# Attention with the scores of two heads mixed with the key products of two others on four row tiles

## The chip, the cores and the metric

One core of a Trainium2 chip (trn2) runs the whole program. The metric is device time in microseconds of one execution; lower is better.

## The reference

```python
x = L0_attn_x                              # 32 sequences x 256 tokens x 128
qkv = x @ qkv_w.T + qkv_b                  # 16 heads of 8
att = jnp.einsum('bhqd,bhkd->bhqk', q, k) / np.sqrt(8)
att = softmax(where(causal, att, -inf))
x = layernorm(x + (att @ v) @ out_w.T + out_b)
...
x = layernorm(x + moe(x))                  # 8 experts of 352, the best 2 of each token
```

The change touches the attention alone. Routing and experts follow it on the same core.

## The kernel before

Attention is one program written out by hand for five engines, with semaphores between them. The work is a loop over 32 sequences `b`, each with 16 heads in four groups of four. The outer loop runs `b` from -3 to 33 and the inner one over steps `g` = 0 to 3. In step (b, g) every engine does a bit of several sequences, so the steps are a software pipeline.

What a head needs is computed twice. First come the **scores** of a group (`scores`, L541), queries by keys, into the tile `ps_s`: eight matmuls, four 256 wide and four 128 wide, each with 32 rows of contraction, head `j` on row tile `j` of TensorE (PE) and into its own PSUM bank. `causal` (L551) adds the mask to them through the identity, one bfloat16 matmul of 128 rows a head. VectorE (DVE) takes the row maximum of two heads at a time from them (`row_max`, L364). After the fourth group `make_parts` (L373) joins the maxima and splits them into two parts, PE turns them (`turn_shift`, L529), ScalarE (ACT) copies them out (`take_shift`, L275), and SyncE (SP) sends them by four DMAs into a row of `dense`, the operand with queries and keys.

A sequence or two later come the **key products** (`products`, L555): keys by queries, with that row as the shift, two heads at a time into `ps_st`, which has room for one such half alone. ACT takes the exponentials of a half (`exponentials`, L303), and only then may PE write the next half. GpSimd (POOL) clears what lies above the diagonal, and `weighted` (L570) multiplies with the values: 16 matmuls of 32 output rows a call, two calls for a pair of groups.

The scores run `LAG` = 6 groups ahead of the key products (`scores_at`). Where both exist, PE's order within a step is written in the loop at the end of its block: scores of all four heads, key products of heads 0 and 1, all four `causal` matmuls, in some steps other work, key products of heads 2 and 3, other work. The scores of the next step wait until both `row_max` of this one are done (L545), the key products wait for the exponentials of the half before (L559).

Other work, by step: g=0 `project` and `split_products` (queries and keys of a later sequence); g=1 `weighted` of the second pair; g=2 `turn_shift`, `turn_heads` and `values`; g=3 `weighted` of the first pair and `turn_mixed`. ACT takes each result out of PSUM between two exponentials (`take_split`, `take_out`, `take_heads`, `take_values`, `take_mixed`). DVE has besides the maxima `take_project` (g=0), `take_low` (g=1), `statistics` and `take_sums` (g=2), and one step of `choose`, the choice of the experts. Of `turn_heads`, the bank is free when `take_low` is done.

Of the kernel before, what the change touches and what calls it, by code (L numbers as in the profile page):

```python
# [6 lines left out]
F32 = mybir.dt.float32  # L7
# [21 lines left out]
ROW = D + TOPK  # L29
LAG = 6  # L30
LOW_STEP = 1
PAIRS = 2
V_AT = HEAD_DIM + 1
V_WIDE = V_AT + QUAD
# [4 lines left out]
def attention(nc, x, xt, wqkv, bqk, bv_columns, wo, wo_rows, bo, bo_columns, wg, cst, consts, kept, dense_rows):  # L39
# [11 lines left out]
    with ctx:  # L51
# [56 lines left out]
        xt_landed = [sem(f"xt_landed{i}") for i in range(XT_RING)]  # L108
        rows_written = [sem(f"rows_written{i}") for i in range(2)]
        dense_landed = [sem(f"dense_landed{i}") for i in range(DENSE_RING)]  # L110
        shift_landed = [sem(f"shift_landed{i}") for i in range(2)]

        split_made, high_ready, split_taken = map(sem, ("split_made", "high_ready", "split_taken"))
        s_done, max_done, joined, rounded, parts_ready, shift_turned, shift_taken = map(
# [42 lines left out]
        @block.sync  # L157
        def _(sp):
            for dst, src in ((wqkv_sb[:, 0:3 * D], wqkv), (bqk_sb[:], bqk)):
                sp.dma_start(dst, src).then_inc(first_loaded, 16)  # L160

            def load_xt(b):
                wait(sp, values_made, b - XT_RING)
                sp.dma_start(xt_sb[:, b % XT_RING, :], xt_v[b]).then_inc(xt_landed[b % XT_RING], 16)

            load_xt(0)
            load_xt(1)
            for dst, src in ((wg_sb[:], wg), (wo_rows_sb[:], wo_rows), (bo_columns_sb[:], bo_columns),
                             (bv_columns_sb[:], bv_columns), (wo_sb[:, 0:D], wo),
                             (bo_sb[:].rearrange("p k d -> p (k d)"), bo)):  # L170
                sp.dma_start(dst, src).then_inc(loaded, 16)
            load_xt(2)
            load_xt(3)

            for b in range(FIRST, LAST):
                if has(b + 4) and b >= 0:
                    load_xt(b + 4)
                if has(b + 3):
                    p = (b + 3) % DENSE_RING
                    wait(sp, split_taken, b + 3)  # L180
                    wait_landed(sp, dense_landed, b + 1, DENSE_LOADS)
                    sp.dma_start(dense_rows[(b + 3) % 2], split[:].rearrange("p s t -> p (s t)").bitcast(F32)).then_inc(
                        rows_written[(b + 3) % 2], 16)
                    wait(sp, st_done, b - 1, 2 * GROUPS, 2 * GROUPS - 1)
                    if b + 3 < DENSE_RING:
                        sp.wait_ge(q_cleared, b + 4)
                        sp.wait_ge(k_cleared, b + 4)
                    sp.dma_start(dense[SHIFT_ROW::SHIFT_STEP, p, :, 0, :].bitcast(F32),
                                 zeros[0:2 * GROUP, :].rearrange("r (g t) -> r g t", g=GROUPS)).then_inc(dense_landed[p], 16)
                if has(b):  # L190
                    wait(sp, xb_ready, b - 2)
                    sp.dma_start(x_sb[:, b % 2, :, :], x_v[b]).then_inc(x_landed[b % 2], 16)
                if has(b + 1):
                    wait(sp, shift_taken, b + 1)
                    for g in range(GROUPS):
                        sp.dma_start(dense[SHIFT_ROW::SHIFT_STEP, (b + 1) % DENSE_RING, g, 0, :].bitcast(F32),
                                     shift_t[2 * GROUP * g:2 * GROUP * (g + 1), :].bitcast(F32)).then_inc(
                            shift_landed[(b + 1) % 2], 16)
                if has(b + 3):
                    wait_landed(sp, rows_written, b + 3)  # L200
                    rows = dense_rows[(b + 3) % 2].rearrange("(i g) (s t) -> i g s t", g=GROUPS, t=L)
                    for r, s in ((1, Q_HIGH), (2, Q_LOW)):
                        sp.dma_start(dense[r::PARTS + 1, p, :, :, :].rearrange("i g s t -> i g (s t)").bitcast(F32),
                                     rows[:, :, s:s + 2, :].rearrange("i g s t -> i g (s t)")).then_inc(
                            dense_landed[p], 16)
                    for w, s in enumerate((Q_HIGH, K_HIGH)):
                        sp.dma_start(dense[0::PARTS + 1, p, :, w, :].bitcast(F32), rows[:, :, s, :]).then_inc(
                            dense_landed[p], 16)
        @block.gpsimd
        def _(pool):  # L210
            pool.memset(zeros[:], 0.0).then_inc(zeroed, 1)
# [44 lines left out]
        def _(act):  # L256
# [17 lines left out]

            def take_shift(b):  # L275
                wait(act, shift_turned, b)
                wait_landed(act, shift_landed, b - 1, GROUPS)
                act.activation(shift_t[:], ps_o[0:2 * HEADS, L:2 * L], ACT.Copy).then_inc(shift_taken, 1)

            def take_heads(b):  # L280
# [28 lines left out]
            for b in range(FIRST, LAST):  # L309
                for g in range(GROUPS):  # L310
                    if has(b):
                        exponentials(b, g, 0)
                    if g == 2 and has(b + 1):
                        take_shift(b + 1)
                    if g == 2 and has(b - 1):
                        take_heads(b - 1)
                    if has(b):
                        exponentials(b, g, 1)
                    if g == 0 and has(b + 3):
                        take_split(b + 3)  # L320
                    if g == 1 and has(b - 1):
# [9 lines left out]
        def _(dve):  # L331
# [32 lines left out]
            def row_max(b, h, half):  # L364
                dve.wait_ge(s_done, 2 * (GROUPS * b + h) + half + 1)
                if h == 0 and half == 0:
                    wait(dve, parts_ready, b - 1)
                j = 2 * half
# [81 lines left out]
            for b in range(FIRST, LAST):  # L450
                for g in range(GROUPS):
                    sb_, h = scores_at(b, g)
                    if g == 0 and has(b - 2):
                        take_project(b - 2)
                    if has(sb_):
                        row_max(sb_, h, 0)
                        row_max(sb_, h, 1)
                    if h == GROUPS - 1 and has(sb_):
                        make_parts(sb_)
                    if g == LOW_STEP and has(b + 3):  # L460
                        take_low(b + 3)
                    if g == 2 and has(b - 2):
                        statistics(b - 2)
                    c, steps = steps_at(b, g)
                    for step in steps:
                        choose(c, step)
                    if g == 2 and has(b - 1):
                        take_sums(b - 1)
                if b == FIRST:
                    router()  # L470

# [1 line left out]
        def _(pe):  # L473
# [64 lines left out]
            def scores(b, h, heads_of):  # L538
                if h == 0:
                    wait_landed(pe, dense_landed, b, DENSE_LOADS)  # L540
                if GROUPS * b + h:  # L541
                    pe.wait_ge(max_done, 2 * (GROUPS * b + h - 1) + heads_of[-1] // 2 + 1)
                p = b % DENSE_RING
                for k in range(BLOCKS - 1, -1, -1):
                    for j in heads_of:  # L545
# [5 lines left out]
            def causal(heads_of):  # L551
                for j in heads_of:
# [3 lines left out]
            def products(b, g, half):  # L556
                if g == 0 and half == 0:
                    wait_landed(pe, shift_landed, b, GROUPS)
# [3 lines left out]
                for k in range(BLOCKS):  # L562
# [5 lines left out]
                last.then_inc(st_done, 1)  # L568

            def weighted(b, m, side):  # L570
                if side == 0:
# [29 lines left out]

            for b in range(FIRST, LAST):
                for g in range(GROUPS):
                    sb_, h = scores_at(b, g)
                    if has(sb_) and not has(b):
                        for pair in ((0, 1), (2, 3)):
                            scores(sb_, h, pair)
                            causal(pair)
                    elif has(sb_):
                        scores(sb_, h, range(GROUP))  # L610
                    if has(b):
                        products(b, g, 0)
                    if g == 0 and has(b - 2):
                        project(b - 2)
                    if has(sb_) and has(b):
                        causal((0, 1))
                        causal((2, 3))
                    if g == 2 and has(b + 1):
                        turn_shift(b + 1)
                    if g == 1 and has(b - 1):  # L620
                        weighted(b - 1, 1, 0)
                    if g == 2 and has(b - 1):
                        turn_heads(b - 1)
                    if g == 3 and has(b):
                        weighted(b, 0, 0)
                    if has(b):
                        products(b, g, 1)
                    if g == 0 and has(b + 3):
                        split_products(b + 3)
                    if g == 1 and has(b - 1):  # L630
# [733 lines left out]
```

## Time and profile before

| | us |
|---|---|
| runs | 1022.11, 1029.50, 1030.66; median 1029.5 |
| the profiled execution | 1025.41 |
| its span in the trace | 1023.7 |
| attention | from 0 to about 470 |
| routing, experts and the last sums | from about 470 to 1023.7 |

The span is the time from the first to the last instruction that the profiler saw; the execution's own time is 1.7 us longer. Matmuls are pipelined: the length of one is longer than the distance to the next, so what a group of matmuls costs is read from its start to the start of the group behind it. PEld is the load of the stationary operand, which runs beside the matmuls.

### The profile page before, as it was taken

What the parts mean: (1) busy time and instruction counts of PE and PEld (TensorE: products, weight loads), DVE (VectorE), ACT (ScalarE), POOL (GpSimd) and SP (SyncE); (2) the same over time, 40 slices, a digit from 0 to 9 for tenths busy, and PEclk for the clock granted to TensorE, in tenths of its full rate; (3) what the DMA queues carried; (4) which work ended last, traced back from release to release, by engine and by line L of the source; (5) the groups of instructions that cost most, each with busy time, mean ns of one, the idle gap of its engine ahead of it and who ended that gap; (6) DMA issues with size and microseconds to landing.
All of it is one profiled execution on the core that took longest, in us unless ns stands there. A gap on an engine that the chain in (4) does not pass through costs nothing. (4 is left out here: it accounts for less than half of the span.)

```text
span 1023.7 us, 22290 instructions
## 1 busy us (share of the span) xinstructions
PE 828.0 (81%) x7658; PEld 628.2 (61%) x7658; DVE 592.0 (58%) x1478; ACT 490.1 (48%) x1150; POOL 551.0 (54%) x719
## 2 busy tenths in 40 slices
PE   5999999999999999998244977778777786878866
PEld 3566666666666666665123877777667776868822
DVE  4667777876777777772793444443444444444536
ACT  1366676676776666666572223222222222322337
POOL 5145555555555555555304565666666666566543
PEclk9999999999999999997676998799999898998979
DMA  5233433333433333320491111111111111111168
GB/s 162 92 113 115 130 126 107 120 124 108 130 127 106 120 118 114 125 72 8 169 165 37 37 44 41 42 46 42 45 43 43 42 46 42 39 42 45 40 224 277
DMA packets 71595, 93.96 MB, mean 92 GB/s; under 512 B 10336, under 2 KB 50016, under 8 KB 71232
## 3 DMA queue, kind: packets, MB, share of 16 engines
q1 hardware_dynamic: 62640, 74.21, 23.2%
q0 software_dynamic: 8704, 17.98, 6.7%
q8 instruction: 66, 1.08, 0.4%
q14 instruction: 41, 0.34, 0.1%
q10 hardware_dynamic: 144, 0.35, 0.1%
HBM read 56.26 MB, written 34.14 MB: 88 GB/s over the span
## 5 line engine op out<-in xcount | busy, mean ns | idle before, releaser
L235 POOL TENSOR_SCALAR_AFFINE_SELECT probs<-probs 128x512 f32<-128x512 f32 x256 | 162.4, 634 | 211.7 <-ACT probs L306 211.6
L306 ACT ACTIVATE probs<-ps_st 128x768 f32<-128x768 f32 x256 | 207.7, 811 | 120.9 <-PE ps_st L566 118.3
L369 DVE TENSOR_REDUCE neg_max<-ps_s 128x6 f32<-128x768 f32 x256 | 232.4, 947 | 55.7 <-PE ps_s L553 55.2
L1105 ACT ACTIVATE act_a<-ps_a 128x352 f32<-128x352 f32 x136 | 63.6, 467 | 302.9 <-remote 159.3
L1086 POOL DMA_INDIRECT picked_rows<-rows_out,pairs x136 | 134.0, 986 | 126.3 <-ACT rows_out L1109 100.9
L1079 POOL DMA_INDIRECT xg<-x_rows,pairs x136 | 131.6, 968 | 79.8 <-issue 40.8
L1143 DVE TENSOR_TENSOR x_low<-ps_xy,x_high 128x128 fp32r<-128x128 f32 x136 | 39.2, 288 | 195.5 <-ACT x_high L1113 101.2
L1214 PE MATMUL ps_xy<-w_sb,h_t 128*128 (+1 forms) x816 | 126.2, 295 | 0.9 <-ACT rows_out L1109 0.9
L1214 PEld LDWEIGHTS ps_xy<-w_sb,h_t 128*128 128x128 f32 (+1 forms) x816 | 117.1, 207 | 6.9 <-issue 6.6
L566 PE MATMUL ps_st<-dense 32*128 32x256 f32 (+1 forms) x1024 | 111.0, 295 | 6.7 <-DMA dense<-shift_t 4.0
L583 PE MATMUL ps_o<-probs,v_ext 128*32 128x256 f32 (+1 forms) x2048 | 113.1, 340 | 0.0
L1196 PE MATMUL ps_a<-w_high,x_high 128*128 x136 | 60.1, 442 | 53.5 <-issue 37.8
L1151 DVE TENSOR_TENSOR h<-act_a,ps_b 128x352 f32<-128x352 f32 x136 | 70.3, 517 | 53.5 <-remote 44.7
L566 PEld LDWEIGHTS ps_st<-dense 32*128 32x128 f32 x1024 | 79.0, 191 | 36.1 <-issue 18.1
L1196 PE MATMUL ps_b<-w_high,x_high 128*128 x136 | 60.3, 443 | 34.3 <-issue 22.4
L553 PE MATMUL ps_s<-mask_bf,ident_bf 128*128 128x256 bf16 x512 | 83.6, 286 | 0.0
L548 PE MATMUL ps_s<-dense 32*128 32x256 f32 (+1 forms) x1024 | 64.4, 311 | 20.4 <-DVE neg_max L369 17.4
L583 PEld LDWEIGHTS ps_o<-probs,v_ext 128*32 128x32 f32 x2048 | 54.4, 111 | 41.8 <-issue 15.3
L548 PEld LDWEIGHTS ps_s<-dense 32*128 32x128 f32 x1024 | 43.9, 193 | 53.3 <-DVE neg_max L369 30.6
L1157 DVE COPY h_t<-ps_h 128x384 f32<-128x384 f32 x136 | 74.9, 551 | 0.4 <-PE ps_h L1228 0.4
L1228 PE MATMUL ps_h<-cst,h 128*128 128x128 f32 x408 | 71.5, 287 | 0.0
L1196 PEld LDWEIGHTS ps_a<-w_high,x_high 128*128 128x128 f32 x136 | 28.1, 207 | 63.9 <-issue 63.8
(182 smaller groups left out, 1418.7 us busy)
## 6 DMA issues: line engine op xcount, KB each, us to landing
dense_rows<-split SPq DMA_DIRECT2D x32, 512.0 KB, 2.7
dense<-dense_rows SPq DMA_DIRECT2D x64, 256.0 KB
dense<-dense_rows SPq DMA_DIRECT2D x64, 128.0 KB
pick<-picked_rows SPq DMA_DIRECT2D x16, 512.0 KB, 5.1
x_rows<-y_all SPq DMA_DIRECT2D x8, 520.0 KB, 8.2
xt_sb<-xt SPq DMA_DIRECT2D x32, 128.0 KB, 3.1
x_sb<-x SPq DMA_DIRECT2D x32, 128.0 KB, 2.4
out<-normal SPq DMA_DIRECT2D x16, 256.0 KB
```

The lines of the kernel that those rows point to most:

```text
L235: last = pool.affine_select(out=part, in_=part, compare_op=ALU.is_ge, fill=0.0, base=0, pattern=[[0, 2 * BLOCKS], [1, P]], channel_multipl ...
L306: act.activation(probs[:, g, 2 * half:2 * half + 2, 0:L + P], ps_st[:, :, 0:L + P], ACT.Exp, scale=float(HEAD_DIM) ** -0.5).then_inc(exp_d ...
L369: v.tensor_reduce(out=neg_max[:, h * GROUP + j:h * GROUP + j + 2, :], in_=ps_s[:, j:j + 2, 0:L + P].rearrange("p b (c t) -> p b c t", t=P) ...
L548: mm(out, dense[rows, p, h, 0, k * P:(k + 1) * P], dense[rows, p, h, 1, 0:(k + 1) * P], start=k == 1, stop=False)
L553: last = mm(ps_s[:, j, P:L + P], ident_bf[:], mask_bf[:], start=False, stop=True)
L566: last = mm(out, dense[rows, p, g, 1, k * P:(k + 1) * P], dense[rows, p, g, 0, k * P:L], start=True, stop=True)
L583: last = mm(ps_o[QUAD * j:QUAD * (j + 1), k * P:L], v_ext[:, b % 2, k, g * GROUP + j, at:at + QUAD], probs[:, g, j, 0:L] if k == 0 else pr ...
L1079: pool.indirect_dma_start(out=xg[:, s % ROWS_IN, :], out_offset=None, in_=x1_rows, in_offset=bass.IndirectOffsetOnAxis(ap=pairs[:, s, 0:1] ...
L1086: pool.indirect_dma_start(out=out_rows, out_offset=bass.IndirectOffsetOnAxis(ap=pairs[:, i, 1:2], axis=0), in_=rows_out[:, i % ROWS_OUT, : ...
L1157: v.tensor_copy(h_t[:, turn % TURNED_RING, :], ps_h[:, turn % 2, 0:len(CHUNKS) * P]).then_inc(h_taken, 1)
L1196: last = mm(out, x_part[:, i % X_RING, :], w_part[:, cols], start=j == 0, stop=j == PARTS - 1)
L1214: last = mm(y_rows_at(i), h_t[0:rows, old % TURNED_RING, c:c + P], w2[0:rows, bass.ds(expert[old] * D + j * EXPERTS * D, D)], start=(j == ...
```

## The change

Four things change, all in the attention:

- **PE** mixes per half of a step: the scores of two heads and the key products of two others go as one set of eight matmuls on the four row tiles. The first set has the scores of heads 2 and 3 with the key products of heads 0 and 1, the second one the others (`CAUSAL_ORDER`). Each set has its own wait for one `row_max` and for the exponentials, and its own `causal` of two heads behind it. The other work lies where it lay, except `turn_shift`, which goes behind the second set.
- **DVE** takes the maximum of heads 2 and 3 first; `take_low` (g=1) and `statistics` (now g=3) lie between the two `row_max` of a step, and `make_parts` and `take_sums` behind the second.
- **ACT** does `take_shift` behind the second exponentials of g=2.
- **SP** sends the shift of groups 0 and 1 where it sent all four, that of groups 2 and 3 after the rows of a later sequence. Each group has its own semaphores, and the key products of a group wait for their own shift.

```diff
+CAUSAL_ORDER = ((2, 3), (0, 1))
@@ sync
                     wait(sp, shift_taken, b + 1)
-                    for g in range(GROUPS):
-                        sp.dma_start(dense[SHIFT_ROW::SHIFT_STEP, (b + 1) % DENSE_RING, g, 0, :].bitcast(F32),
...
+                    send_shift(b + 1, 0)
+                    send_shift(b + 1, 1)
...
+                if has(b + 1):
+                    send_shift(b + 1, 2)
+                    send_shift(b + 1, 3)
@@ scalar
                     if has(b):
                         exponentials(b, g, 0)
-                    if g == 2 and has(b + 1):
-                        take_shift(b + 1)
                     if g == 2 and has(b - 1):
                         take_heads(b - 1)
                     if has(b):
                         exponentials(b, g, 1)
+                    if g == 2 and has(b + 1):
+                        take_shift(b + 1)
@@ vector
                     if has(sb_):
                         row_max(sb_, h, 0)
+                    if g == LOW_STEP and has(b + 3):
+                        take_low(b + 3)
+                    if g == 3 and has(b - 2):
+                        statistics(b - 2)
+                    if has(sb_):
                         row_max(sb_, h, 1)
                     if h == GROUPS - 1 and has(sb_):
                         make_parts(sb_)
-                    if g == LOW_STEP and has(b + 3):
-                        take_low(b + 3)
-                    if g == 2 and has(b - 2):
-                        statistics(b - 2)
+                    if g == 2 and has(b - 1):
+                        take_sums(b - 1)
                     c, steps = steps_at(b, g)
                     for step in steps:
                         choose(c, step)
-                    if g == 2 and has(b - 1):
-                        take_sums(b - 1)
@@ tensor
+            def score_products(b, h, pos):
+                if h == 0 and pos == 0:
+                    wait_landed(pe, dense_landed, b, DENSE_LOADS)
                 if GROUPS * b + h:
-                    pe.wait_ge(max_done, 2 * (GROUPS * b + h - 1) + heads_of[-1] // 2 + 1)
+                    pe.wait_ge(max_done, 2 * (GROUPS * b + h - 1) + pos + 1)
...
+            def products(b, g, pos):
+                sb_, h = scores_at(b, g)
+                scored = score_products(sb_, h, pos) if has(sb_) else None
+                keyed = key_products(b, g, pos) if has(b) else None
+                for turn in range(2):
+                    if scored:
+                        scored(1 - turn)
+                    if keyed:
+                        keyed(turn)
...
-                    elif has(sb_):
-                        scores(sb_, h, range(GROUP))
-                    if has(b):
-                        products(b, g, 0)
+                    products(b, g, 0)
                     if g == 0 and has(b - 2):
                         project(b - 2)
-                    if has(sb_) and has(b):
-                        causal((0, 1))
-                        causal((2, 3))
-                    if g == 2 and has(b + 1):
-                        turn_shift(b + 1)
+                    if scored:
+                        causal(0)
                     if g == 1 and has(b - 1):
                         weighted(b - 1, 1, 0)
                     if g == 2 and has(b - 1):
                         turn_heads(b - 1)
                     if g == 3 and has(b):
                         weighted(b, 0, 0)
-                    if has(b):
-                        products(b, g, 1)
+                    products(b, g, 1)
+                    if scored:
+                        causal(1)
+                    if g == 2 and has(b + 1):
+                        turn_shift(b + 1)
```

On PE, in the middle of the attention, this stands before in a step g=1 (L548 scores, L566 key products, L553 `causal`, L583 `weighted`):

```order
L548 MATMUL ps_s<-dense 128x256 [waits max_done]
L548 MATMUL ps_s<-dense 128x256 x3
L548 MATMUL ps_s<-dense 128x128 x4
L566 MATMUL ps_st<-dense 128x256 [waits exp_done]
L566 MATMUL ps_st<-dense 128x256
L566 MATMUL ps_st<-dense 128x128 x2
L553 MATMUL ps_s<-mask_bf,ident_bf 128x256 x4
L583 MATMUL ps_o<-probs,v_ext 32x256 [waits masked,out_t_ready]
```

And this stands there now (L558 scores, L578 key products, L564 `causal`, L607 `weighted`):

```order
L558 MATMUL ps_s<-dense 128x256 [waits exp_done,shift_landed1_1,max_done]
L558 MATMUL ps_s<-dense 128x256
L578 MATMUL ps_st<-dense 128x256 x2
L558 MATMUL ps_s<-dense 128x128 x2
L578 MATMUL ps_st<-dense 128x128 x2
L564 MATMUL ps_s<-mask_bf,ident_bf 128x256 x2
L607 MATMUL ps_o<-probs,v_ext 32x256 [waits masked,out_t_ready]
L607 MATMUL ps_o<-probs,v_ext 32x256 x3
L607 MATMUL ps_o<-probs,v_ext 32x128 x4
L558 MATMUL ps_s<-dense 128x256 [waits exp_done,max_done]
```

The key products moved in between the scores, and the wait for the exponentials now stands ahead of the scores too. The eight scores of a step became twice four, each with one `row_max` to wait for, and two of the four `causal` matmuls moved behind the second set.

On DVE, in steps g=1 and g=2, before (L369 `row_max`, L375 to L381 `make_parts`, L360 `take_low`, L397 and L401 `statistics`, L407 `take_sums`):

```order
L375 TENSOR_TENSOR neg_max<-neg_max 128x16 [waits max_done]
L379 CAST parts<-neg_max 128x32 [waits shift_turned,joined]
L381 TENSOR_TENSOR parts<-neg_max,parts 128x32 [waits rounded]
L360 SCALAR_TENSOR_TENSOR split<-ps_m,bqk_sb,split 128x256 [waits rows_written1,high_ready]
L360 SCALAR_TENSOR_TENSOR split<-ps_m,bqk_sb,split 128x256
L369 TENSOR_REDUCE neg_max<-ps_s 128x6 [waits parts_ready,s_done]
L369 TENSOR_REDUCE neg_max<-ps_s 128x6 [waits s_done]
L397 BN_STATS stats<-y 128x6 [waits y_ready]
```

And now (L377 `row_max`, L368 `take_low`, L383 to L389 `make_parts`, L415 `take_sums`):

```order
L368 SCALAR_TENSOR_TENSOR split<-ps_m,bqk_sb,split 128x256 [waits rows_written1,high_ready]
L368 SCALAR_TENSOR_TENSOR split<-ps_m,bqk_sb,split 128x256
L377 TENSOR_REDUCE neg_max<-ps_s 128x6 [waits s_done]
L383 TENSOR_TENSOR neg_max<-neg_max 128x16 [waits max_done]
L387 CAST parts<-neg_max 128x32 [waits shift_turned,joined]
L389 TENSOR_TENSOR parts<-neg_max,parts 128x32 [waits rounded]
L377 TENSOR_REDUCE neg_max<-ps_s 128x6 [waits parts_ready,s_done]
L377 TENSOR_REDUCE neg_max<-ps_s 128x6 [waits s_done]
L415 RECIPROCAL rsum<-raw 128x32 [waits heads_ready,heads_taken]
```

`take_low` moved ahead of the second `row_max` and of `make_parts`, and `statistics` out of g=2.

## Rows read from the trace of the kernel before

**Rows 1.** Busy us (instructions) of PE, PEld, DVE, ACT, POOL; PEclk, DMA, GB/s; mid-attention.

```profile
80.00:400.00 320.00, 297.26 (x3755) 201.20 (x3754) 240.45 (x481) 221.38 (x414) 175.27 (x298) 1.00 0.37 120
```

**Rows 2.** Who waited, 80 to 400 us: in total, times, longest.

```profile
PE ps_s L548 <- DVE neg_max L369: 10.5, 23, 0.5
PE ps_st L566 <- DMA dense<-shift_t: 2.5, 5, 0.8
```

**Rows 3.** Timeline of PE, a step g=1: start, length, work.

```profile
209.23 0.45 PE L548 MATMUL ps_s<-dense 32*128 32x256 f32 x8 [0.46 <-DVE neg_max L369]
209.51 0.40 PE L566 MATMUL ps_st<-dense 32*128 32x256 f32 x4
209.84 0.61 PE L553 MATMUL ps_s<-mask_bf,ident_bf 128*128 128x256 bf16 x4
210.38 0.86 PE L583 MATMUL ps_o<-probs,v_ext 128*32 128x256 f32 x16
211.17 0.44 PE L566 MATMUL ps_st<-dense 32*128 32x256 f32 x4
211.54 0.86 PE L583 MATMUL ps_o<-probs,v_ext 128*32 128x256 f32 x16
212.33 0.45 PE L548 MATMUL ps_s<-dense 32*128 32x256 f32 x8
```

**Rows 4.** Timeline of PE, on through steps g=2, 3 and 0.

```profile
212.94 0.61 PE L553 MATMUL ps_s<-mask_bf,ident_bf 128*128 128x256 bf16 x4
213.39 0.38 PE L534 MATMUL ps_o<-cst,parts 128*32 128x128 f32 x2
214.05 0.66 PE L512 MATMUL ps_m<-cst,out_t 128*128 128x128 f32 x4 [0.28 <-DVE split L360]
214.63 0.44 PE L566 MATMUL ps_st<-dense 32*128 32x256 f32 x4
215.20 0.73 PE L502 MATMUL ps_m<-wqkv_sb,xt_sb 128*128 128x136 f32 x4
215.86 0.45 PE L548 MATMUL ps_s<-dense 32*128 32x256 f32 x8
...
218.96 0.44 PE L520 MATMUL ps_m<-cst,heads 128*128 128x128 f32 x2
219.32 0.45 PE L548 MATMUL ps_s<-dense 32*128 32x256 f32 x8
...
219.96 0.70 PE L527 MATMUL ps_m<-wo_sb,heads_t 128*128 128x136 f32 x4
220.50 0.60 PE L553 MATMUL ps_s<-mask_bf,ident_bf 128*128 128x256 bf16 x4
...
221.40 1.13 PE L495 MATMUL ps_m<-xt_sb,wqkv_sb 128*128 128x256 f32 x4
222.99 0.45 PE L548 MATMUL ps_s<-dense 32*128 32x256 f32 x8 [0.46 <-DVE neg_max L369]
```

**Rows 5.** Timeline of ACT, the same stretch.

```profile
211.65 0.81 ACT L306 ACTIVATE probs<-ps_st 128x768 f32<-128x768 f32 x1 [0.90 <-PE ps_st L566]
...
220.04 0.81 ACT L306 ACTIVATE probs<-ps_st 128x768 f32<-128x768 f32 x1 [0.23 <-PE ps_st L566]
...
222.57 0.84 ACT L266 ACTIVATE split<-ps_m,bqk_sb 128x256 fp32r<-128x256 f32 x2 [0.24 <-PE ps_m L495]
```

**Rows 6.** Timeline of DVE, the same stretch.

```profile
210.27 1.82 DVE L369 TENSOR_REDUCE neg_max<-ps_s 128x6 f32<-128x768 f32 x2 [1.09 <-PE ps_s L553]
...
221.04 0.16 DVE L391 TENSOR_TENSOR choice<-ps_m,choice 128x16 f32<-128x16 f32 x1
```

**Rows 7.** PE's timeline late in attention, and a window there (columns as rows 1).

```profile
447.31 0.69 PE L548 MATMUL ps_s<-dense 32*128 32x256 f32 x8 [1.52 <-DVE neg_max L369]
...
451.92 0.46 PE L548 MATMUL ps_s<-dense 32*128 32x256 f32 x8
...
448.00:450.00 2.00, 2.00 (x18) 1.06 (x20) 1.00 (x2) 0.81 (x1) 0.64 (x1) 0.50 0.00 0
```

More of the change, by code:

```diff
@@ L110, in attention @@
         dense_landed = [sem(f"dense_landed{i}") for i in range(DENSE_RING)]
-        shift_landed = [sem(f"shift_landed{i}") for i in range(2)]
+        shift_landed = [[sem(f"shift_landed{i}_{g}") for i in range(2)] for g in range(GROUPS)]
         split_made, high_ready, split_taken = map(sem, ("split_made", "high_ready", "split_taken"))
@@ L164, in load_xt, with send_shift @@
                 sp.dma_start(xt_sb[:, b % XT_RING, :], xt_v[b]).then_inc(xt_landed[b % XT_RING], 16)
+            def send_shift(b, g):
+                sp.dma_start(dense[SHIFT_ROW::SHIFT_STEP, b % DENSE_RING, g, 0, :].bitcast(F32),
+                             shift_t[2 * GROUP * g:2 * GROUP * (g + 1), :].bitcast(F32)).then_inc(
+                    shift_landed[g][b % 2], 16)
             load_xt(0)
@@ L194, in _ @@
                     wait(sp, shift_taken, b + 1)
-                    for g in range(GROUPS):
-                        sp.dma_start(dense[SHIFT_ROW::SHIFT_STEP, (b + 1) % DENSE_RING, g, 0, :].bitcast(F32),
-                                     shift_t[2 * GROUP * g:2 * GROUP * (g + 1), :].bitcast(F32)).then_inc(
-                            shift_landed[(b + 1) % 2], 16)
+                    send_shift(b + 1, 0)
+                    send_shift(b + 1, 1)
                 if has(b + 3):
@@ L276, in take_shift @@
                 wait(act, shift_turned, b)
-                wait_landed(act, shift_landed, b - 1, GROUPS)
+                for g in range(GROUPS):
+                    wait_landed(act, shift_landed[g], b - 1)
                 act.activation(shift_t[:], ps_o[0:2 * HEADS, L:2 * L], ACT.Copy).then_inc(shift_taken, 1)
@@ L367, in row_max @@
                     wait(dve, parts_ready, b - 1)
-                j = 2 * half
+                j = CAUSAL_ORDER[half][0]
                 v.tensor_reduce(out=neg_max[:, h * GROUP + j:h * GROUP + j + 2, :],
@@ L536, in turn_shift, with of_block @@
                 last.then_inc(shift_turned, 1)
-            def scores(b, h, heads_of):
-                if h == 0:
+            def score_products(b, h, pos):
+                if h == 0 and pos == 0:
                     wait_landed(pe, dense_landed, b, DENSE_LOADS)
                 if GROUPS * b + h:
-                    pe.wait_ge(max_done, 2 * (GROUPS * b + h - 1) + heads_of[-1] // 2 + 1)
+                    pe.wait_ge(max_done, 2 * (GROUPS * b + h - 1) + pos + 1)
                 p = b % DENSE_RING
-                for k in range(BLOCKS - 1, -1, -1):
-                    for j in heads_of:
+                def of_block(k):
+                    for j in CAUSAL_ORDER[pos]:
                         rows = slice(QUAD * j, QUAD * (j + 1))
@@ L549, in scores, with causal, key_products @@
                            start=k == 1, stop=False)
-            def causal(heads_of):
-                for j in heads_of:
+                return of_block
+            def causal(pos):
+                for j in CAUSAL_ORDER[pos]:
                     last = mm(ps_s[:, j, P:L + P], ident_bf[:], mask_bf[:], start=False, stop=True)
                 last.then_inc(s_done, 1)
-            def products(b, g, half):
-                if g == 0 and half == 0:
-                    wait_landed(pe, shift_landed, b, GROUPS)
+            def key_products(b, g, half):
+                if half == 0:
+                    wait_landed(pe, shift_landed[g], b)
                 if 2 * (GROUPS * b + g) + half:
@@ L561, in products, with of_block @@
                 p = b % DENSE_RING
-                for k in range(BLOCKS):
+                def of_block(k):
                     for c in range(2):
@@ L567, in products @@
                                   start=True, stop=True)
-                last.then_inc(st_done, 1)
+                    if k == 1:
+                        last.then_inc(st_done, 1)
+                return of_block
+            def products(b, g, pos):
[7 more added lines that the diff above has]
+                        keyed(turn)
             def weighted(b, m, side):
@@ L603, in _ @@
                 for g in range(GROUPS):
[L604 to L608, printed above, removed]
-                    elif has(sb_):
-                        scores(sb_, h, range(GROUP))
-                    if has(b):
-                        products(b, g, 0)
+                    scored = has(scores_at(b, g)[0])
+                    products(b, g, 0)
                     if g == 0 and has(b - 2):
                         project(b - 2)
-                    if has(sb_) and has(b):
-                        causal((0, 1))
-                        causal((2, 3))
-                    if g == 2 and has(b + 1):
-                        turn_shift(b + 1)
+                    if scored:
+                        causal(0)
                     if g == 1 and has(b - 1):
```

## The prediction

> **What bounds the kernel now.** I read the busy times of the middle of the attention first, then the waits, then one period on the timeline.
>
> From 80 to 400 us PE is busy 297 us of 320, DVE 240, ACT 221, POOL 175, and the granted clock is 1.00, its higher level of 2.4 GHz [rows 1]. PE is the engine to look at, but it waits as well. In this stretch the scores waited 23 times for `row_max`, once a sequence, 10.5 us in all [rows 2]; so a period, one sequence, is 320 / 23 = 13.91 us. An undisturbed one is 13.76 us, from 209.23 to 222.99 [rows 3, 4]. The difference, 0.15, is mostly the late shift DMAs (some late in the PE rows, 2.5 us / 23 = 0.11) [rows 2].
>
> The timeline gives each piece of PE's work from start to next start [rows 3, 4]:
>
> - scores of four heads 0.28 (209.23 to 209.51), key products of two heads behind them 0.33, key products alone 0.37 (211.17 to 211.54);
> - four `causal` 0.54 ahead of `weighted` (209.84 to 210.38), 0.45 ahead of `turn_shift` (212.94 to 213.39);
> - a call of `weighted` 0.79, `turn_shift` 0.66 - 0.28 of waiting = 0.38, `turn_heads` 0.58, `values` 0.66, `turn_mixed` 0.36 (218.96 to 219.32), `project` 0.54;
> - `split_products` 1.13, less about 0.08 in which the next group starts before the last matmul ends (`turn_heads`: 0.66 long, next start after 0.58) = 1.05.
>
> So a step g=1 is 0.28 + 0.33 + 0.54 + 0.79 + 0.37 + 0.79 = 3.10, the distance from 209.23 to 212.33: no wait in it. g=0 has 0.46 of waiting for `row_max` behind `split_products`, g=2 has 0.28 for `take_low` and 0.20 between the second key products and `values` (214.63 to 215.20 is 0.57, not 0.37). The period is about 12.8 of PE work and 0.94 of waiting.
>
> **The change, part by part: PE's work.** Two row tiles with key products take 0.37, four with scores no longer, so a tile's stream sets the time. A mixed set should therefore cost what key products alone cost, 0.37; I take 0.38. Two sets replace 0.28 + 0.33 + 0.37 = 0.98 by 0.76 a step. `causal` comes in two pairs: 0.11 a matmul (0.45 / 4), and 0.10 once where `weighted` or a set follows (0.54 - 4 x 0.11), so a pair is 0.32 there and 0.22 ahead of other work.
>
> - g=0: 0.38 + 0.54 + 0.32 + 0.38 + 0.22 + 1.05 = 2.89
> - g=1: 2 x (0.38 + 0.32 + 0.79) = 2.98
> - g=2: 0.38 + 0.22 + 0.58 + 0.38 + 0.22 + 0.38 + 0.66 = 2.82
> - g=3: 2.98 + 0.36 = 3.34
>
> Together 12.03, some 0.75 less than before. The gain is smaller than 4 x 0.22 because `causal` now pays its 0.10 twice in a step.
>
> The row on which that 0.10 rests is the pair 0.54 and 0.45: PE loses 0.10 between `causal` and the 32-column tiles of `weighted`, and nothing between `causal` and `turn_shift` [rows 3, 4]. The Trainium skill (TensorEngine Tiling (Array Packing), Key Properties) says that changing the tiling mode drains the engine. I count 21 changes a period before and 23 after; the two more would be 0.2 a period, 6 us in all, and the sum above holds them. Without them the sum would come out 6 us lower. The trace agrees where `weighted` follows and not where `turn_shift` does.
>
> **The waits that go.** The scores' wait of 0.46: in g=0 the first `row_max` starts when `take_project` is done, 221.04 + 0.16 - 219.96 = 1.24 after `project`, and takes 1.82 / 2 = 0.91 [rows 4, 6], so the next first set may start 2.15 after `project`. PE gets there after 0.54 + 0.32 + 0.38 + 0.22 + 1.05 = 2.51. Before, both maxima had to be done, 1.24 + 1.82 = 3.06, and 222.99 is 3.03 behind 219.96. In the other steps `row_max` starts 0.43 after `causal` (209.84 to 210.27), and a half has a whole half step of cover. The 0.28 for `take_low` goes, since it no longer lies behind the second `row_max` and `make_parts`. The 0.15 of late shift DMAs goes: the first group's shift is alone ahead of the first set, and the last two groups are needed two and three steps later, so their place behind four other DMAs on SP is covered. If it were not, each late landing would cost PE up to the 0.8 of the longest wait [rows 2].
>
> **The waits that come.** The wait for the exponentials now holds the scores too. From a half's key products to the next half: 0.48 until ACT starts (211.17 to 211.65), 0.81, and the way back to PE [rows 3, 5]. That way is not shown clean: exponentials that start at 220.04 end at 220.85, and key products started 0.37 before 221.40, at 221.03, so it is at most 0.18; it is not below zero. I take 0.06, near the answer of `row_max` to PE, where the 3.06 and 3.03 above leave next to nothing, and keep 0.18 as the upper end. A half then needs at least 1.35. PE's half steps with `weighted` take 0.38 + 0.32 + 0.79 = 1.49, so they are covered by 0.14. Three places are not:
>
> - g=0: `project` needs `heads_t`, 1.00 after `turn_mixed` (218.96 to 219.96); PE arrives after 0.36 + 0.38 = 0.74. With 0.06 of that 1.00 taken as slack: 0.20.
> - g=1, second set: ACT does `take_split` from 222.57 - 221.40 = 1.17 after `split_products` for 0.84 [rows 4, 5], then the exponentials for 0.81, then 0.06: 2.85 or so. PE arrives after 1.05 + 1.49 = 2.54: 0.30.
> - g=2, second set: 0.48 + 0.81 + 0.06 = 1.35 against 0.38 + 0.22 + 0.58 = 1.18 on PE: 0.20 with a little for `take_out` ahead of it on ACT.
>
> What is queued behind these waits on PE is the set, its `causal` and all later work; DVE then starts its maximum later by as much, within its cover. In g=3 `take_values` ends 1.3 after `values`; exponentials and 0.06 make 2.17, against 0.66 + 1.49 = 2.15 on PE: nothing. `take_shift` lies behind the second exponentials of g=2, where ACT is idle until `values` is done, and `turn_shift` ahead of `values`: the shift leaves some 3 us before the first set that needs it.
>
> DVE's work is 240.45 / 23 = 10.45 a period, ACT's 221.38 / 23 = 9.63 [rows 1]: both below the period that follows.
>
> **The sum.** 12.03 + 0.20 + 0.30 + 0.20 = 12.73 a period, against 13.91: 1.18 less. Both kinds of products exist together in 122 steps, 30.5 periods: 36 us. The profiled execution took 1025.4, so 989; the median of the runs shown is 4 us above it, which the forecast leaves out. The part behind the attention is untouched.
>
> **Rivals.**
>
> *PE's work alone.* If ACT's chain hides (all three waits gone), the period is 12.03: 1025.4 - 30.5 x 1.88 = 968. Against it: each of the three is worked out from durations that repeat from period to period.
>
> *ACT's answers are slower.* With 0.18 for the way back, 0.12 more at the two exponential waits and some 0.04 at the halves with 0.14 of cover, and with `project` at its full 0.26, the period is about 13.1; with 0.1 more on several sets, for the three or four semaphores that each now waits for, 13.4: 1000 to 1010. For it: every wait now stands ahead of eight matmuls instead of four.
>
> *No gain.* Either the sets don't mix, and cost the 0.28 + 0.33 = 0.61 of before (8 x 0.23 = 1.84 more, 13.9 of PE work), or ACT's other work (`take_split` 0.84, two `take_out`, `heads_t` and the others, 3.3 in all) all falls between exponentials and the next set: 8 x 1.35 + 3.3 = 14.1. That is 13.9 to 14.1 a period, 1025 to 1031. Against the first: the scores already run on four tiles in 0.28. Against the second: PE's other work gives ACT 0.54 a half for it. A rule of the Trainium skill (TensorEngine Tiling (Array Packing), PSUM Bottleneck) points this way: tiling speeds up TensorE but not the emptying of PSUM. The three waits above agree with it in part.
>
> *Slower: the clock falls.* At 445.8 to 447.3 PE waited 1.52 us for `row_max`; in the window behind it the granted clock is 0.50, the lower level of 1.2 GHz, and the step from 447.31 to 451.92 took 4.61 instead of 3.10 [rows 7]: 1.5 a fall. If PE's new waits in g=1 and g=2 bring one fall in each period, it costs more than the 1.18 gained: 14.25 a period, 1036. It decides from 0.8 falls a period on. Against it: with 0.94 of waiting a period the clock was at 1.00 throughout 80 to 400, and the new waits are shorter, 0.70 in all.
>
> **How the numbers follow.** The forecast has 0.60 (its own range 979 to 998), slower answers 0.18 (1000 to 1010), PE's work alone 0.08 (968), no gain 0.08 (1025 to 1031), the clock 0.06 (1036). The range takes the first three: 968 to 1012, with 2 beyond the upper one, which leaves out 0.14. A measurement here can tell about 1% from no change. Faster by over 1%: 0.86; within 1%: 0.08; slower: 0.06.
>
> **What would show it.** In the profile after: sets on PE that take 0.37 to 0.39; no wait of scores for `row_max`; waits of sets for the exponentials, once in g=1 and once in g=2, and one of `project` for `heads_t`; a period near 12.7; a granted clock of 1.00 from 80 to 370. A set of over 0.5, a wait for the exponentials at all eight sets, or a clock below 1.00 would make it wrong.

## The result, and the profile after

| | before | after |
|---|---|---|
| median of 10 runs each, side by side | 1026.06 | 982.65 |
| lowest to highest | 1015.49 to 1032.13 | 977.59 to 986.91 |
| the profiled execution, its span | 1025.41, 1023.7 | 984.16, 982.4 |

The ratio is 0.9594 (95% interval 0.9552 to 0.9637): faster by 4%. The attention gives all of it: ACT's first activation of the routing starts at 457.7 us instead of 499.1, 41.4 earlier, and from there to the end of the span it is 524.7 against 524.6. (ACT's last work of the attention before ends at 491.6, not at about 470.) Of e2 and e7 below, some runs are over 1.5% slower than the fastest; the times and ratios given there leave them out, while the trace of e2 is one of theirs, of 1029.09 us.

Busy time in the middle of the attention after, columns as in [rows 1], and who waited on PE there (in total, times, longest):

```profile
80.00:370.00 290.00, 276.62 (x3781) 176.33 (x3774) 238.69 (x484) 215.21 (x414) 177.30 (x300) 1.00 0.41 132
```

```profile
PE ps_s L558 <- DVE neg_max L377: 5.4, 24, 0.2
PE ps_m L536 <- ACT heads_t L309: 4.3, 23, 0.2
PE ps_s L558 <- ACT probs L314: 3.8, 23, 0.2
```

A period is 290 / 23 = 12.61, against 13.91 [rows 1, 2]. The granted clock stays at 1.00, its higher level. The waits for `take_low` and for shift DMAs are gone; three waits that the profile counts at about 0.2 each are left. One period on the timeline of PE after, to set against [rows 3, 4] (L558 scores, L578 key products, L564 `causal`, L607 `weighted`):

```profile
200.96 0.39 PE L558 MATMUL ps_s<-dense 32*128 32x256 f32 x2
...
201.59 0.70 PE L536 MATMUL ps_m<-wo_sb,heads_t 128*128 128x136 f32 x4 [0.19 <-ACT heads_t L309]
202.13 0.38 PE L564 MATMUL ps_s<-mask_bf,ident_bf 128*128 128x256 bf16 x2
202.44 0.38 PE L558 MATMUL ps_s<-dense 32*128 32x256 f32 x2
...
202.82 0.39 PE L564 MATMUL ps_s<-mask_bf,ident_bf 128*128 128x256 bf16 x2
203.05 1.03 PE L504 MATMUL ps_m<-xt_sb,wqkv_sb 128*128 128x256 f32 x4
204.01 0.38 PE L558 MATMUL ps_s<-dense 32*128 32x256 f32 x2
204.02 0.39 PE L578 MATMUL ps_st<-dense 32*128 32x256 f32 x2
204.23 0.22 PE L558 MATMUL ps_s<-dense 32*128 32x128 f32 x2
204.24 0.22 PE L578 MATMUL ps_st<-dense 32*128 32x128 f32 x2
204.40 0.39 PE L564 MATMUL ps_s<-mask_bf,ident_bf 128*128 128x256 bf16 x2
204.72 0.86 PE L607 MATMUL ps_o<-probs,v_ext 128*32 128x256 f32 x16
205.80 0.38 PE L558 MATMUL ps_s<-dense 32*128 32x256 f32 x2 [0.23 <-DVE neg_max L377]
...
207.29 0.38 PE L558 MATMUL ps_s<-dense 32*128 32x256 f32 x2
...
207.68 0.39 PE L564 MATMUL ps_s<-mask_bf,ident_bf 128*128 128x256 bf16 x2
207.96 0.63 PE L521 MATMUL ps_m<-cst,out_t 128*128 128x128 f32 x4
208.75 0.38 PE L558 MATMUL ps_s<-dense 32*128 32x256 f32 x2 [0.16 <-ACT probs L314]
...
209.13 0.39 PE L564 MATMUL ps_s<-mask_bf,ident_bf 128*128 128x256 bf16 x2
209.36 0.38 PE L543 MATMUL ps_o<-cst,parts 128*32 128x128 f32 x2
209.58 0.63 PE L511 MATMUL ps_m<-wqkv_sb,xt_sb 128*128 128x136 f32 x4
210.20 0.38 PE L558 MATMUL ps_s<-dense 32*128 32x256 f32 x2
...
213.55 0.39 PE L558 MATMUL ps_s<-dense 32*128 32x256 f32 x2
```

A set takes 0.38 to 0.39 (202.44 to 202.82, 204.01 to 204.40). The steps are 3.05, 3.28, 2.91 and 3.35 (from 200.96 to 204.01, 207.29, 210.20 and 213.55): 12.59 in all, and most periods have this length to 0.02.

The wait in g=1 is put down to `row_max`. The maximum that this set needs is the second of g=0, and ACT's timeline beside DVE's shows which came last:

```profile
202.75 1.81 DVE L377 TENSOR_REDUCE neg_max<-ps_s 128x6 f32<-128x768 f32 x2
```

```profile
204.12 0.84 ACT L273 ACTIVATE split<-ps_m,bqk_sb 128x256 fp32r<-128x256 f32 x2 [0.37 <-PE ps_m L504]
204.85 0.81 ACT L314 ACTIVATE probs<-ps_st 128x768 f32<-128x768 f32 x1
...
207.43 0.39 ACT L280 ACTIVATE out_t<-ps_o 128x256 f32<-128x256 f32 x1 [0.32 <-PE ps_o L607]
207.79 0.81 ACT L314 ACTIVATE probs<-ps_st 128x768 f32<-128x768 f32 x1
```

The maximum was done at 204.56, the exponentials behind `take_split` at 205.66, and the set starts at 205.80. So it is the exponentials that it waits for; in g=2 they end at 208.60, and the set starts at 208.75.

A fourth wait does not show in the list. `turn_heads` starts 0.28 behind its `causal` pair (207.68 to 207.96), where `turn_shift` starts 0.23 behind one, and 0.14 after `take_out` (L280) ends at 207.82: some 0.05 of waiting. The list counts idle time from the modelled end of the matmul ahead, which lies behind the point where the next one could start.

### The profile page after: what moved, and what is told of

Same layout as the page of the kernel before. It is cut to its first block and busy times, and to the rows that moved or that the text cites. A ratio compares the mean times of both kernels' runs of the same rounds, so it can differ in the third digit from the quotient of the medians.

```text
span 982.4 us, 22539 instructions
## 1 busy us (share of the span) xinstructions
PE 802.5 (82%) x7658; PEld 597.4 (61%) x7658; DVE 586.8 (60%) x1478; ACT 481.0 (49%) x1150; POOL 552.5 (56%) x719
## 5 line engine op out<-in xcount | busy, mean ns | idle before, releaser
L377 DVE TENSOR_REDUCE neg_max<-ps_s 128x6 f32<-128x768 f32 x256 | 241.2, 952 | 37.4 <-PE ps_s L564 31.6
L558 PE MATMUL ps_s<-dense 32*128 32x256 f32 (+1 forms) x1024 | 118.1, 307 | 18.1 <-ACT probs L314 8.8
L558 PEld LDWEIGHTS ps_s<-dense 32*128 32x128 f32 x1024 | 82.5, 192 | 77.2 <-issue 49.8
L578 PE MATMUL ps_st<-dense 32*128 32x256 f32 (+1 forms) x1024 | 116.7, 306 | 3.2 <-ACT probs L314 2.4
L607 PE MATMUL ps_o<-probs,v_ext 128*32 128x256 f32 (+1 forms) x2048 | 113.5, 341 | 0.0
L564 PE MATMUL ps_s<-mask_bf,ident_bf 128*128 128x256 bf16 x512 | 104.2, 287 | 0.0
L607 PEld LDWEIGHTS ps_o<-probs,v_ext 128*32 128x32 f32 x2048 | 54.8, 111 | 50.1 <-issue 22.4
L578 PEld LDWEIGHTS ps_st<-dense 32*128 32x128 f32 x1024 | 78.5, 189 | 6.3 <-issue 4.0
```

Source lines behind the costliest of these rows:

```text
L607: last = mm(ps_o[QUAD * j:QUAD * (j + 1), k * P:L], v_ext[:, b % 2, k, g * GROUP + j, at:at + QUAD], probs[:, g, j, 0:L] if k == 0 else pr ...
```

## The experiments

"Before" and "after" are the two kernels above; times and ratios are against runs of before on the same chip. The period of an experiment is read from the starts of the first exponentials of successive sequences in its trace.

**e1: the sets not mixed.** Is it the order within a set that lets four row tiles work at once?

```diff
-                for turn in range(2):
-                    if scored:
-                        scored(1 - turn)
-                    if keyed:
-                        keyed(turn)
+                if scored:
+                    scored(1)
+                    scored(0)
+                if keyed:
+                    keyed(0)
+                    keyed(1)
```

> The changed kernel with the sets not mixed: in each half the four score matmuls of two heads go first, then the four key products of two heads; all waits, and the order on every other engine, stay. Theory (the gain is PE's stream: four row tiles at once): a half costs 0.28 to 0.37 for the scores and 0.33 for the key products instead of 0.38, so 0.23 to 0.32 more eight times a period, 1.8 to 2.6 us, of which the 0.6 of waits left in the changed kernel's period absorb a part: a period of 13.8 to 14.6 instead of 12.6, 1020 to 1045 us. Rival (the gain is in the waits that became shorter, by halves and by order): a period of at most 12.9, 983 to 992 us.

989.62 us, ratio 0.9605 (0.9535 to 0.9675); the period is 12.65, 0.06 more than after. The theory as it stood fell. One set of e1 on PE, which stands in the program as two 256-wide scores, two 128-wide scores, two 256-wide and two 128-wide key products:

```profile
205.54 0.38 PE L558 MATMUL ps_s<-dense 32*128 32x256 f32 x2
205.55 0.38 PE L578 MATMUL ps_st<-dense 32*128 32x256 f32 x2
205.76 0.22 PE L558 MATMUL ps_s<-dense 32*128 32x128 f32 x2
205.78 0.22 PE L578 MATMUL ps_st<-dense 32*128 32x128 f32 x2
205.93 0.39 PE L564 MATMUL ps_s<-mask_bf,ident_bf 128*128 128x256 bf16 x2
```

The wide key products start 0.01 behind the wide scores and 0.21 ahead of the narrow scores, which come before them in the program: by these records, what waits for its own row tile does not hold up what goes to another. The set takes 0.39 all the same. So e1 does not say that four tiles are worth nothing; it still has four. e7 asks that.

**e7: both kinds of a set on the same two row tiles.**

```diff
-CAUSAL_ORDER = ((2, 3), (0, 1))
+CAUSAL_ORDER = ((0, 1), (2, 3))
```

> The changed kernel with the scores of heads 0 and 1 in the set with the key products of heads 0 and 1, so that a set has its eight matmuls on two row tiles instead of four; all else stays. Theory (after e1: the order within a set is nothing, but four tiles must have work in it): a set takes 0.65 to 0.70 instead of 0.38, 2.2 to 2.6 a period, less up to 0.6 of waits that it covers: 14.2 to 15.2 a period, 1035 to 1065 us. Rival (two halves with two waits are the gain, tiles are not): at most 12.9 a period, below 995 us.

1046.59 us, ratio 1.0142 (1.0074 to 1.0209): the gain is gone. The time also holds a stretch from 30 to 71 us at a granted clock of 0.50, where after has 1.00, so it is the period that tells what the sets cost: 14.11, at a granted clock of 1.00 from 80 to 370, against 12.59 after. A set on its PE:

```profile
200.10 0.38 PE L558 MATMUL ps_s<-dense 32*128 32x256 f32 x2
200.32 0.28 PE L578 MATMUL ps_st<-dense 32*128 32x256 f32 x2
200.44 0.23 PE L558 MATMUL ps_s<-dense 32*128 32x128 f32 x2
200.50 0.27 PE L578 MATMUL ps_st<-dense 32*128 32x128 f32 x2
200.70 0.39 PE L564 MATMUL ps_s<-mask_bf,ident_bf 128*128 128x256 bf16 x2
```

0.60 instead of 0.38: 8 x 0.22 = 1.76 a period, of which 1.52 is seen. The theory holds, with a set a little shorter than the 0.65 to 0.70 that I gave it. All else in this kernel is as after, so the pairing of halves on different tiles is what makes PE's work short. The finer waits, which this kernel keeps, do not bring the gain by themselves.

**e2, e3, e4: the edits beside PE's sets, undone one at a time.** e2 sends the four shifts together, and the key products of the first group wait for all:

```diff
-                    send_shift(b + 1, 0)
-                    send_shift(b + 1, 1)
+                    for g in range(GROUPS):
+                        send_shift(b + 1, g)
...
-                if half == 0:
-                    wait_landed(pe, shift_landed[g], b)
+                if g == 0 and half == 0:
+                    for h in range(GROUPS):
+                        wait_landed(pe, shift_landed[h], b)
```

> The changed kernel with the shift sent as before: all four groups in one go, and the key products of the first group wait for all four. Theory (SP's edit is needed once PE is faster): the shift is copied at 210.31, four sends of 0.62 are issued by 212.8, and land some 1.3 later, 0.5 behind the first set at 213.55: 0.5 a period, 15 us more, 998 us. Rival (the four DMAs are covered as they were in most periods before): 981 to 986 us.

1014.35 us, ratio 0.9895 (0.9845 to 0.9946). In the middle of the attention periods are 13.23 where all goes well, and up to 15.7. PE's waits in it from 80 to 370 us:

```profile
PE ps_s L555 <- DMA dense<-shift_t: 18.3, 21, 2.6
```

Every period waits (21 in the stretch) and is 0.64 longer at least, some far more. The theory's direction and place hold; its 0.5 was too little for the good periods, and it left the long ones out. The longest hold more than a wait:

```profile
303.75 0.38 PE L555 MATMUL ps_s<-dense 32*128 32x256 f32 x2 [1.68 <-DMA dense<-shift_t]
...
306.23 1.91 PE L501 MATMUL ps_m<-xt_sb,wqkv_sb 128*128 128x256 f32 x4
```

Behind the wait of 1.68 the granted clock is 0.50 from 304.9 to 308.1, its lower level, and `split_products` is 1.91 long instead of the 1.03 after. This is the fall that the prediction's slower rival feared; here it comes behind a late shift.

e3 turns the shift behind the first `causal` pair of g=2, and copies it ahead of `take_heads`:

```diff
                     if scored:
                         causal(0)
+                    if g == 2 and has(b + 1):
+                        turn_shift(b + 1)
...
-                    if g == 2 and has(b + 1):
-                        turn_shift(b + 1)
```

> The changed kernel with the shift turned behind the first causal pair of g=2, and copied ahead of take_heads, as before. Theory: the parts are ready at 208.30, PE would be there at 207.9; it waits 0.4, then turn_heads comes 0.6 later than now; the 0.22 of turn_shift are saved behind the second set and the 0.16 wait for the exponentials goes, so 0.3 to 0.4 a period, 9 to 12 us more: 992 to 996 us. Rival (the place does not matter, DVE's maxima come in time anyway): 981 to 986 us.

997.57 us, ratio 0.9711 (0.9644 to 0.9778); the period is 12.97, 0.38 more, as the theory had it, and the time 1.6 above its range. PE's new wait in it:

```profile
PE ps_o L543 <- DVE parts L389: 6.2, 22, 0.3
```

e4 gives DVE its order of before (`take_low` behind `make_parts`, `statistics` in g=2):

```diff
-                    if g == LOW_STEP and has(b + 3):
-                        take_low(b + 3)
...
                         make_parts(sb_)
+                    if g == LOW_STEP and has(b + 3):
+                        take_low(b + 3)
```

> The changed kernel with DVE's order of before: take_low behind the second maximum and make_parts in g=1, statistics and one step of choose ahead of take_sums in g=2. Theory: take_low ends at about 209.3 instead of 206.6, and turn_heads, which needs the bank, starts 1.3 later than at 207.96; with the 0.16 wait behind it gone 1.1 to 1.2 a period, 33 to 37 us more: 1015 to 1020 us. Rival (DVE has 17% idle and the order is covered): 981 to 990 us.

1016.85 us, ratio 0.9883 (0.9815 to 0.995); the period is 13.58, 0.99 more (1.1 to 1.2 expected). The wait is where it should be:

```profile
PE ps_m L521 <- DVE split L368: 22.3, 21, 1.1
```

**e5: PE's sets alone.** e2, e3 and e4 together, so that only PE's sets and their waits are new.

> The changed kernel with SP's sending, the shift's turn and copy, and DVE's order all as before: PE's sets alone are new. Undone one by one they cost 0.65, 0.38 and 0.99 a period. Theory (they wait for overlapping stretches, so the largest counts: turn_heads waits for take_low whether or not the shift is turned ahead of it, and an earlier copy sends the shift earlier): a period of 13.4 to 13.7 with some late landings, 1010 to 1025 us. Rival (the three add up): 14.6 a period, 1045 us, slower than the kernel before.

1032.08 us, ratio 1.0002 (0.9956 to 1.0048): nothing is gained. Good periods are 13.6, as the theory has it, and not the 14.6 of the rival; an undisturbed one before is 13.76. But late landings of the shift come on top, and a granted clock of 0.50 behind two of them (one wait of 1.68, one of 1.55), up to 2.5 in a period, so that the mean is 14.08, and the time missed the theory's upper end by 7 us. Five waits share PE's time, the first, second and fourth of which the change's other edits take away:

```profile
PE ps_m L518 <- DVE split L365: 8.2, 21, 0.4
PE ps_o L540 <- DVE parts L386: 5.9, 21, 0.3
PE ps_s L555 <- DVE neg_max L374: 5.5, 22, 0.6
PE ps_s L555 <- DMA dense<-shift_t: 5.2, 6, 1.7
PE ps_s L555 <- ACT probs L311: 3.1, 20, 0.2
```

**e6: SP's edit alone, on the kernel before.**

```diff
-                    for g in range(GROUPS):
-                        sp.dma_start(dense[SHIFT_ROW::SHIFT_STEP, (b + 1) % DENSE_RING, g, 0, :].bitcast(F32),
...
+                    send_shift(b + 1, 0)
+                    send_shift(b + 1, 1)
```

> The kernel before with SP's edit alone: shift of groups 0 and 1 ahead of the rows, 2 and 3 behind them, a semaphore for each group. Periods before are 13.76, with late ones up to 14.84; their mean is 14.05. Theory (the late ones are late shift DMAs, and only those): every period 13.76, 9 us less than before, a ratio of 0.991. Rival (the late ones come from something else, or the first group lands as late): a ratio of 0.997 to 1.003.

1025.95 us, ratio 0.9934 (0.9886 to 0.9982), some 7 us. Every period from the third on is 13.75 to 13.78 up to the last two, and no wait for the shift is left. The late shift DMAs were the whole of the irregular time before.

**e8: all but the sets.** PE's order of before with the other edits of after.

```diff
-                for turn in range(2):
...
+                elif has(sb_) and pos == 0:
+                    scored = score_products(sb_, h, 0, True)
...
-                    pe.wait_ge(max_done, 2 * (GROUPS * b + h - 1) + pos + 1)
+                    pe.wait_ge(max_done, 2 * (GROUPS * b + h - 1) + (2 if both else pos + 1))
```

> The changed kernel with PE's order of before: the scores of four heads in one run that waits for both maxima, key products by themselves, four causal matmuls together; the edits on SP, ACT, DVE and of the shift's turn stay. Theory (neither half of the change works by itself): the wait of 0.46 in g=0 stays, since both maxima are waited for; the 0.28 for take_low goes; in g=2 the scores wait 0.6 for the second maximum of g=1, which now lies behind take_low; no late shift: about 13.8 a period, 1015 to 1024 us, a ratio of 0.987 to 0.994. Rival (the order on the other engines brings most of the gain, as the small cost of e1 could be read): a period of 13.1 or less, below 1005 us.

1031.93 us, ratio 1.0035 (1.0001 to 1.007), against 0.987 to 0.994 expected; the period is 13.93 (13.8 expected). The two waits are the ones that the theory names, on its PE:

```profile
208.50 0.45 PE L558 MATMUL ps_s<-dense 32*128 32x256 f32 x8 [0.46 <-DVE neg_max L377]
...
212.29 0.46 PE L558 MATMUL ps_s<-dense 32*128 32x256 f32 x8 [0.62 <-DVE neg_max L377]
```

The rival falls: the other edits bring nothing without the sets.

**i3: two moves beyond the change**, `split_products` ahead of the second `causal` pair in g=0, and `project` behind the first.

```diff
                     products(b, g, 0)
-                    if g == 0 and has(b - 2):
-                        project(b - 2)
                     if scored:
                         causal(0)
+                    if g == 0 and has(b - 2):
+                        project(b - 2)
...
                     products(b, g, 1)
+                    if g == 0 and has(b + 3):
+                        split_products(b + 3)
                     if scored:
                         causal(1)
```

> The changed kernel with two moves in step g=0 on PE: split_products ahead of the second causal pair, and project behind the first causal pair. Theory: the wait of 0.23 in g=1 is for the exponentials behind take_split (the profile names row_max, whose needed run ended 1.2 us earlier), so it goes as split_products starts 0.23 earlier; the wait of 0.19 for heads_t is filled with the causal pair, of which the exponentials of g=0 give back 0.1 at most: a period of 12.25 to 12.5 instead of 12.59, 972 to 980 us, a ratio of 0.948 to 0.956. Rival (the g=1 wait is for row_max): the second row_max of g=0 comes later by split_products' 0.96, and the period is 12.6 or more.

987.33 us, ratio 0.9563 (0.9527 to 0.9598): no difference from after that these runs can tell. The period is 12.54, between theory and rival. The wait of g=1 shrinks, on its PE:

```profile
204.19 0.38 PE L564 MATMUL ps_s<-mask_bf,ident_bf 128*128 128x256 bf16 x2
204.50 0.39 PE L558 MATMUL ps_s<-dense 32*128 32x256 f32 x2
...
205.20 0.86 PE L607 MATMUL ps_o<-probs,v_ext 128*32 128x256 f32 x16
206.07 0.39 PE L558 MATMUL ps_s<-dense 32*128 32x256 f32 x2
```

From `weighted` to the second set of g=1 it is 0.87 instead of 1.08, 0.08 above the 0.79 without a wait, though the maximum of g=0 now comes later: the wait was for the exponentials. But g=0 gets 0.17 longer (201.28 to 204.50, 3.22 against 3.05), and takes most of it back:

```profile
201.92 0.70 PE L536 MATMUL ps_m<-wo_sb,heads_t 128*128 128x136 f32 x4
202.74 0.38 PE L558 MATMUL ps_s<-dense 32*128 32x256 f32 x2
```

The `causal` pair fills the wait for `heads_t`, as the theory has it, but the second set now waits for the exponentials: it starts 0.82 behind `project` instead of 0.54, and 0.14 after they end on ACT (201.79 + 0.81 = 202.60), so the theory's "0.1 at most" was 0.28. And the pair behind `split_products` pays the 0.31 ahead of a set (204.19 to 204.50), where it paid 0.23 ahead of `split_products`.

## Why the prediction came out

**The time.** The sum gave 989 for the profiled execution, which took 984.2, and 1.18 a period; between 80 us and the end of the steady stretch 1.30 is seen. The likeliest case was the right one. Not all of its terms were, and some of its errors cancel:

- *A set at 0.38*: 0.38 to 0.39. That it costs what key products alone cost is right, and e7 shows why: its two tiles would take 0.60. That the eight matmuls must alternate for it, as e1's theory supposed, is wrong.
- *The steps*: 3.05, 3.28, 2.91, 3.35 against 3.09, 3.28, 3.02, 3.34 with their waits. The largest miss is `turn_shift`, 0.22 instead of 0.38 (209.36 to 209.58). The 0.28 that was taken from its 0.66 counts from the modelled end of `turn_shift` [rows 4]; by its 0.22 the wait for `take_low` before was 0.44. In the same way `split_products` takes 0.96 instead of 1.05, and the wait for `row_max` behind it was 0.63 (222.99 less 221.40 and 0.96), not 0.46. PE's work before was shorter, and its waits were longer, than the prediction has it.
- *The three waits*: 0.20, 0.30, 0.20 forecast. From start to start, the one for `heads_t` is 0.25 (201.59 less 200.96 and 0.38; the list shows 0.19), so the 0.06 that was taken off as slack was not there. In g=1 it is 0.29 (205.80 less 204.72 and 0.79), in g=2 0.21 (208.75 less 207.96 and 0.58), and i3 moved the one of g=1 as the cause asks. ACT's way back is 0.14 to 0.15, not the 0.06 I took; 0.18 was the upper end. That the waits came out alike is in part luck. In g=1 PE also gets there sooner, but `take_split` starts 1.07 behind `split_products` (at 204.12) and the exponentials 0.73 behind `take_split`, where 1.17 and 0.84 were forecast. In g=2 PE gets there later, by the wait of `turn_heads`.
- *Together*: 12.59 instead of 12.73, 0.14 x 30.5 = 4 of the 5 us by which the forecast was too careful.
- *The late shift DMAs*: 0.15 a period, from the stretch of 80 to 400 us. Over the whole attention the mean period before was 14.05, and 13.78 in e6, which has none of them: 0.27. e6 is 7 us faster than before, the term was 4.6.
- *The clock* stayed at its higher level from 80 to 370 us; the fall that the slower rival needs did not come. In other orders it came, behind waits of 1.68 (e2) and 1.55 (e5) for the shift.

**What the sum could not show.** The sum goes through the new order as a whole, with all edits in it, and so the total held. But where the prediction prices the edits on other engines by themselves, it takes the waits that stand in the profile before: 0.28 for `take_low`, 0.15 for the late shifts. That step failed. The sets alone bring nothing (e5: 1.0002), all the rest alone nothing (e8: 1.0035), both together 4%. DVE's new order, credited with 0.28, is worth 0.99 in the new program (e4), and SP's edit, credited with 0.15, at least 0.64 (e2): as PE's work gets shorter, answers that came in time no longer do. The worth of such an edit is the wait that would stand in the profile after without it. How much of the gain would be left if each set waited for both maxima was not tested.

The Trainium skill (TensorEngine Tiling (Array Packing), PSUM Bottleneck) says that tiling speeds up TensorE but not the emptying of PSUM. The trace agrees in part: the three waits and that of `turn_heads` are for ACT to take results out of PSUM, together some 0.8 of 12.59.

## What to carry to other kernels

Where matmuls use part of the array's rows, put such ones next to each other that use different rows: here their order within the run mattered little (12.65 against 12.59 a period), and which rows they use a lot (0.60 against 0.38 a set). When one engine's work gets shorter, go through every answer that it waits for once more, in the new order: here the new order on the other engines was worth nothing with PE's old order, and the whole gain with the new one. And a wait that a profile puts down to one of two engines is settled by looking up when each of them was done.

## What was unexpected

In e1 matmuls start ahead of others that stand before them in the program, when those wait for their own row tile: wide key products at 205.55, the narrow scores that precede them at 205.76. The ends of matmuls in a trace are modelled, but the period agrees: 12.65, 0.06 from the mixed order. On the same two tiles (e7) the matmuls start in the order of the program, and the set takes 0.60.

`causal` costs 0.10 more where a set or `weighted` follows (204.40 to 204.72 is 0.32 for two), and nothing ahead of `turn_shift` (209.13 to 209.36, 0.23), though both leave the full array for tiles.
